# Looking embeddings up by columns of 32 samples from one joined table, instead of by tiles of 128 samples from 39 tables

### What is the reference?

```python
e = stack([tbl_f[ids[:, f]] for f in range(39)], axis=1)      # (512, 39, 16)
x = e
for W in (W0 (128, 39*39), W1 (128, 128*39)):                 # two interaction layers
    inter = (x[:, :, None, :] * e[:, None, :, :]).reshape(B, -1, 16)
    x = einsum('bid,hi->bhd', inter, W)
    outs.append(x.sum(axis=-1))
h = concatenate([outs[0], outs[1], dense_ctx], axis=1)        # (512, 272)
y = relu(relu(h @ W_top1 + b1) @ W_top2 + b2) @ W_top3        # (512, 1)
```

### What was edited?

- 32 fields are looked up with indirect DMAs from one joined table: a DMA takes 4 samples x 32 fields, so 8 make a column of 32 samples and there are 128 in all. The 7 other fields (1000 rows each) are done with one-hot matrices for all four tiles.
- The first three columns are put into `embT` by four partition-shifting copies on ScalarE and four on VectorE. Later columns are stored to DRAM (`store_rows`) and read back with fields on partitions (`load_x`), into three buffers; ScalarE and VectorE split them there (`split_x`). The transposes of the split tile on TensorE are gone.
- The rows for the diagonals are read back by tile (`load_emb`), split at step 10 of the tile, and stored with one DMA; the 32 diagonal loads of a tile stay. All of this is issued by SyncE, in the order shown.
- Column k is split at step 4(k-1), the first step of its predecessor, and its base row is picked one step later. Steps are one sequence over all 16 columns (`END` = 64), and grams of tile t start at step 16t + 14, 13, 12 or 11.
- W1 is loaded in three parts.

```diff
+NS = 7
+NL = F - NS
+LOOKUPS = B * NL // P
+PER_COL = LOOKUPS // ALL
+BUFS = 3
+DIRECT = BUFS
+G_START = [14, 13, 12, 11]
+G_STEPS = [(0, 2), (2, 3), (3, 5), (5, 6), (6, 8), (8, 10), (10, 11), (11, 13), (13, 14), (14, 16)]
+G_LAST = [(0, 2), (2, 4), (4, 6), (6, 8), (8, 10)]
+SPLIT_AT = 10
+LATE_COLS = 15
...
+def base_step(k):
+
+    return STEPS * (k - 1) + (1 if k <= LATE_COLS else 0)
+
+
+def split_step(k):
+
+    return base_step(k) - (1 if k <= LATE_COLS else 2)
...
+            def store_rows(k):
+
+                sp.wait_ge(looked_up[k], 16 * PER_COL)
+                sp.dma_start(bass.AP(rows_dram, k * CB * NL * D, [[D, P], [P * D, PER_COL], [1, D]]),
+                             rows_sb[:, k * PER_COL:(k + 1) * PER_COL, :]).then_inc(rows_stored[k], 16)
+
+            def load_x(k):
+
+                t, cols = k // COLS, slice(k * CB, (k + 1) * CB)
+                if k >= BUFS:
+                    sp.wait_ge(x_lo_done, k - BUFS + 1)
+                sp.wait_ge(small_stored[t], 16)
+                sp.dma_start(x_f[NL:F, k % BUFS, :].rearrange("f (s d) -> f s d", d=D),
+                             small_dram[cols, :, :].rearrange("s f d -> f s d")).then_inc(x_small_in[k % BUFS], 16)
+                if k >= DIRECT:
+                    sp.wait_ge(rows_stored[k], 16)
+                    sp.dma_start(x_f[0:NL, k % BUFS, :].rearrange("f (s d) -> f s d", d=D),
+                                 rows_dram[cols, :, :].rearrange("s f d -> f s d")).then_inc(x_in[k % BUFS], 16)
+
+            def load_emb(t):
+                for k in range(t * COLS, (t + 1) * COLS):
+                    sp.wait_ge(rows_stored[k], 16)
+                if t > 0:
+                    sp.wait_ge(emb_lo_done, 2 * t)
+                sp.dma_start(emb_rows[:, :], rows_dram[t * P:(t + 1) * P, :, :].rearrange("s f d -> s (f d)")
+                             ).then_inc(emb_in, 16)
+
+            def store_emb(t):
+                sp.wait_ge(emb_lo_done, 2 * (t + 1))
+                sp.dma_start(e_dram[t * P:(t + 1) * P, :, :], emb_split[:, :, :]).then_inc(emb_stored, 16)
+
+            def diagonals(t, c):
+                sp.wait_ge(emb_stored, 16 * (t + 1))
+                if t == 0:
+                    sp.wait_ge(diag_zero, c + 1)
+                else:
+                    sp.wait_ge(g_done, (t - 1) * SLOTS + NG * (c + 1))
+                for k in range(GB):
+                    rows = e_dram[t * P + c * CB:t * P + (c + 1) * CB, :, :].rearrange("(g k) d f -> k d g f", k=GB)
+                    sp.dma_start(e_diag[c][k * D:(k + 1) * D, k, :, :].bitcast(F32), rows[k, :, :, :]
+                                 ).then_inc(diag_in[c], 16)
...
+            store_small(0)
+            load_x(0)
...
+            store_rows(3)
+            load_x(3)
+            load_emb(0)
+            store_rows(4)
+            load_x(4)
...
             for t in range(TILES):
-                diagonals(t)
+                k = COLS * (t + 1)
+                store_emb(t)
+                diagonals(t, 0)
+                diagonals(t, 1)
+                if t < TILES - 1:
+                    store_rows(k + 1)
+                    load_x(k + 1)
+                diagonals(t, 2)
+                diagonals(t, 3)
+                if t < TILES - 1:
+                    store_rows(k + 2)
+                    load_x(k + 2)
+                    store_rows(k + 3)
+                    load_x(k + 3)
+                    load_emb(t + 1)
+                if t < TILES - 2:
+                    store_rows(k + 4)
+                    load_x(k + 4)
...
-            for t in range(TILES):
-                look_up(t)
+            pool.wait_ge(index_ready, 1)
+            for i in range(LOOKUPS):
+                pool.indirect_dma_start(
+                    rows_sb[:, i, :], None, tables,
+                    bass.IndirectOffsetOnAxis(ap=index_sb[:, i:i + 1], axis=0),
+                ).then_inc(looked_up[i // PER_COL], 16)
...
+            def split_x(k):
+
+                if k >= 2:
+                    act.wait_ge(sel_done, STEPS * (k - 1))
+                if k < DIRECT:
+                    act.wait_ge(looked_up[k], 16 * PER_COL)
...
+                else:
+                    act.wait_ge(x_small_in[k % BUFS], 16 * (k // BUFS + 1))
+                    act.wait_ge(x_in[k % BUFS], 16 * (k // BUFS))
+                    copy(embT[0:F, k % 2, :], x_f[:, k % BUFS, :]).then_inc(x_hi_done, 1)
...
+            for n in range(END):
+                k, s = divmod(n, STEPS)
+                if n + 1 < END:
+                    products_hi(n + 1)
+                if n in SPLIT_X_AT:
+                    split_x(SPLIT_X_AT[n])
+                if n > 0:
+                    for i in grams(n - 1):
+                        take_gram(i)
+                if n in BASE_AT:
+                    take_base(BASE_AT[n])
...
+                if n % SLOTS == SPLIT_AT:
+                    split_emb(n // SLOTS, 0)
+                    split_emb(n // SLOTS, 1)
```

More of the change, by code:

```diff
@@ L32 @@
          12500, 1000, 1000, 125000, 125000, 1000, 1250, 125000, 12500, 12500]
[L33 to L46, removed]
+ROWS_A, SPAN_A = 1000, 8
+KEYS_A = ROWS_A // SPAN_A
+NS = 7
+NL = F - NS
+FIELDS_A = [f for f in range(F) if SIZES[f] == ROWS_A][0:NS]
+ORDER = [f for f in range(F) if f not in FIELDS_A] + FIELDS_A
+WA = SPAN_A * D
+LOOKUPS = B * NL // P
+PER_COL = LOOKUPS // ALL
 LAST = STEPS - 1
@@ L87, in pair_tables @@
     return partner, left
[L90 to L94, removed]
-    return uses
[L98 to L114, removed]
@@ L117 @@
[L117 to L140, removed]
@@ L143, in part @@
[L143 to L154, removed]
+def base_step(k):
+    return STEPS * (k - 1) + (1 if k <= LATE_COLS else 0)
+def split_step(k):
+    return base_step(k) - (1 if k <= LATE_COLS else 2)
+BASE_AT = {base_step(k): k for k in range(1, ALL)}
@@ new lines, with t_uses, t_count, grams @@
+SPLIT_X_AT = {split_step(k): k for k in range(1, ALL)}
+TURN_AT = {STEPS * (k + 1) + (1 if k + 2 <= LATE_COLS else 0): k for k in range(ALL)}
+def t_uses():
+    uses = [("base", 0)]
+    for n in range(END + 1):
+        if n in BASE_AT:
+            uses.append(("base", BASE_AT[n]))
+        if n in TURN_AT:
+            uses.append(("xT", TURN_AT[n]))
+    return uses
+T_USES = t_uses()
+def t_count(use):
+    return T_USES.index(use) + 1
+def grams(n):
+    for t in range(TILES):
+        i = n - t * SLOTS - G_START[t]
+        pattern = G_STEPS if t < TILES - 1 else G_LAST
+        if 0 <= i < len(pattern):
+            return [t * SLOTS + g for g in range(*pattern[i])]
+    return []
@@ new lines, in layer2_at, with z_tile, build @@
+def layer2_at(n):
+    for t in range(TILES - 1):
+        i = n - t * SLOTS - G_START[t] - len(G_STEPS)
+        if 0 <= i < Z_STEPS:
+            return t, i * F // Z_STEPS, (i + 1) * F // Z_STEPS
+    return None
+def z_tile(n):
+    for t in range(TILES - 1):
+        if n == t * SLOTS + G_START[t] + len(G_STEPS) + Z_STEPS:
+            return t
+    return None
+def build(nc, small_ids, ids, first_rows, keys, tables_a, marks, dense3, sel, ident, w0a, w0b, w1, wt1, wt1d3, wt2, wt3, b1,
+          b2, tables, out):
@@ L217, in build @@
         prod_lo_flat = prod_lo[:, :, :, :].rearrange("p s a n -> p (s a n)")
[L218 to L221, removed]
+        hot = [prod_lo_flat[0:KEYS_A, i * NS * P:(i + 1) * NS * P] for i in range(3)] + [x1T_hi_flat[0:KEYS_A, 0:NS * P]]
+        apart = base_sb[0:KEYS_A, :, :].rearrange("p a n -> p (a n)")[:, 0:NS * P]
         w0a_sb = prod[:, 0, :, :].rearrange("p a n -> p (a n)")[:, 0:(CHUNKS + 1) * H]
@@ L267, in build @@
         small_a_in = sem("small_a_in")
-        small_b_in = sem("small_b_in")
-        looked_up = [[sem(f"looked_up{t}_{p}") for p in range(PARTS)] for t in range(TILES)]
+        looked_up = [sem(f"looked_up{k}") for k in range(ALL)]
+        small_stored = [sem(f"small_stored{t}") for t in range(TILES)]
+        rows_stored = [sem(f"rows_stored{k}") for k in range(ALL)]
+        x_in = [sem(f"x_in{i}") for i in range(BUFS)]
+        x_small_in = [sem(f"x_small_in{i}") for i in range(BUFS)]
+        rows_hi_done = sem("rows_hi_done")
+        rows_lo_done = sem("rows_lo_done")
+        x_hi_done = sem("x_hi_done")
+        x_lo_done = sem("x_lo_done")
+        emb_in = sem("emb_in")
         rows_ready = sem("rows_ready")
@@ L388, in selector @@
             def selector(c):
[L389 to L399, removed]
-                if q == 0:
-                    pe.wait_ge(emb_lo_done, count(tile, PARTS, PARTS))
-                    if tile > 0:
-                        pe.wait_ge(g_taken, count(tile, SLOTS, -3 * NG))
-                if q == 2:
-                    t_turn(tile, ("emb", 0))
-                if q == 3 and tile > 0:
-                    pe.wait_ge(embT_done, count(tile, 3, 1))
-                for k in range(4):
-                    mm = nc.tensor.transpose(emb_ps(tile, q)[0:SPLIT, k * P:(k + 1) * P],
```

(249 more changed lines are left out.)

628 lines of the change are left out of this document (204 added, 424 removed).

### What does the profiler show before the change?

How to read it: one execution, slowest core, us unless ns; L and a number is a source line. 1 busy time by engine, 2 the same in 40 slices (tenths; PEclk the granted TensorE clock), 3 DMA queues, 4 the chain that set the end, 5 groups by cost and what they waited for, 6 DMA issues and landing times.

```text
span 264.7 us, 3671 instructions
## 1 busy us (share of the span) xinstructions
PE 232.7 (88%) x1292; PEld 197.2 (75%) x1292; DVE 182.0 (69%) x210; ACT 164.2 (62%) x239; POOL 126.2 (48%) x118
## 2 busy tenths in 40 slices
PE   1898956967698999999899999998999999779996
PEld 1877653644386878898687889877788998669994
DVE  3486956697885789767779986678988669552200
ACT  5927514354549889624888963487898157789122
POOL 4778777887877787877778885000000000000000
PEclk9997967799779999999999999999999999999999
DMA  6996014222201332221033222002311100000000
GB/s 186 308 374 183 6 23 67 42 38 39 32 5 13 65 47 36 38 37 9 6 56 58 36 40 36 6 0 41 61 25 33 30 16 1 0 2 1 2 0 0
DMA packets 19559, 13.23 MB, mean 50 GB/s; under 512 B 13867, under 2 KB 18379, under 8 KB 19332
## 3 DMA queue, kind: packets, MB, share of 16 engines
q1 hardware_dynamic: 15892, 12.05, 18.5%
q0 software_dynamic: 3648, 0.94, 4.2%
HBM read 10.35 MB, written 2.62 MB: 49 GB/s over the span
## 4 chain that ended last, share of the span: by engine, by line
PE 64%; DVE 15%; ACT 13%; issue 5%; DMA 1%; SPq 0%; DVEq 0%; ACTq 0%
PE gz_ps L489 13%; PE x_ps L460 8%; ACT gram_sb L689 7%; PE x_ps L461 7%; PE x_ps L462 7%; PE sel_ps L441 6%; DVE prod_lo L869 4%; ACT prod_hi L689 3%; PE gz_ps L579 3%; PE gz_ps L479 3%; DVE gram_sb L989 2%; DVE prod L893 2%; PE gz_ps L481 2%; PE gz_ps L480 2%; PE t_ps L424 2%
## 5 line engine op out<-in xcount | busy, mean ns | idle before, releaser
L378 POOL DMA_INDIRECT emb<-tbl_dram,ids_sb x114 | 126.0, 1105 | 37.2 <-issue 34.5
L869 DVE TENSOR_TENSOR prod_lo<-prod,prod_hi 128x1024 fp32r<-128x1024 f32 x48 | 58.6, 1220 | 20.8 <-ACT prod_hi L689 20.8
L689 ACT ACTIVATE prod_hi<-prod 128x1024 fp32r<-128x1024 f32 x64 | 60.4, 948 | 19.5 <-DVE prod L893 17.9
L893 DVE TENSOR_TENSOR prod<-sel_ps,base_sb 128x1024 f32<-128x1024 f32 x48 | 58.5, 1221 | 10.2 <-PE sel_ps L441 8.7
L460 PE MATMUL x_ps<-prod_hi,w_hi 128*128 128x512 f32 x96 | 40.2, 419 | 7.0 <-DVE prod_lo L869 5.4
L689 ACT ACTIVATE gram_sb<-gz_ps 128x320 f32<-128x320 f32 x64 | 42.7, 775 | 4.5 <-PE gz_ps L481 4.4
L461 PE MATMUL x_ps<-prod_lo,w_hi 128*128 128x512 f32 x96 | 39.0, 406 | 0.0
L489 PEld LDWEIGHTS gz_ps<-gram_sb,w_sb 128*128 128x128 f32 x312 | 37.1, 192 | 2.4 <-ACT gram_sb L689 1.4
L462 PE MATMUL x_ps<-prod_hi,w_lo 128*128 128x512 f32 x96 | 38.8, 404 | 0.0
L489 PE MATMUL gz_ps<-gram_sb,w_sb 128*128 128x128 f32 x312 | 37.7, 276 | 0.1
L441 PE MATMUL sel_ps<-embT,sel_r 79*128 79x512 f32 x96 | 32.7, 424 | 2.5 <-DVE prod L893 2.5
(11 more groups left out here) (125 smaller groups left out, 299.8 us busy)
## 6 DMA issues: line engine op xcount, KB each, us to landing
e_dram<-emb_split SPq DMA_DIRECT2D x64, 40.0 KB
e_diag<-e_dram SPq DMA_DIRECT2D x128, 20.0 KB
w_sb<-w_dram SPq DMA_DIRECT2D x1, 2496.0 KB, 14.6
emb<-tbl_dram,ids_sb POOLq DMA_INDIRECT x114, 2.7
wt_sb<-wt_dram SPq DMA_DIRECT2D x2, 512.0 KB
gram_sb<-tables_a_dram SPq DMA_DIRECT2D x1, 640.0 KB, 4.2
gram_sb<-tables_b_dram SPq DMA_DIRECT2D x1, 640.0 KB, 6.5
prod<-w0a_dram SPq DMA_DIRECT2D x1, 448.0 KB, 7.1
```

Source lines behind the costliest of these rows:

```text
L378: pool.indirect_dma_start(emb[:, tile, f * D:(f + 1) * D], None, tables[f], bass.IndirectOffsetOnAxis(ap=ids_sb[:, tile * F + f:tile * F + ...
L689: return nc.scalar.activation(o, i, ACT.Copy)
L869: return nc.vector.tensor_tensor(o, whole, hi, ALU.subtract)
L893: nc.vector.tensor_tensor(prod[:, s, :, :], sel_ps[s % 2][:, :, :], base, ALU.mult).then_inc(mult_done, 1)
```

### How fast was the old version?

| what | value |
|---|---|
| median of 3 runs | 266.83 us (263.94 to 269.09) |
| profiled execution | 266.45 us |
| its span | 264.7 us |
| PE busy | 232.7 us (88%) |
| DVE busy | 182.0 us (69%) |
| ACT busy | 164.2 us (62%) |
| POOL busy | 126.2 us (48%) |
| granted TensorE clock, mean | 0.961 |

### What happened to the run time?

Change in run time: +7.2%.

The changed kernel takes 284.71 us (median of 4 runs, 282.74 to 285.23), the kernel before 265.6 us beside it (4 runs): a ratio of 1.072, with a 95% interval of 1.064 to 1.080. Some executions of a kernel are slow (over 1.5% above its fastest); a median in this document is of all runs and a ratio of the fast ones alone, so the two can differ by about 1%. The profiled execution took 282.74 us, its span is 280.9 us, 16.2 us more than before. The prediction was 286 us.

A forecast was written before the change was run, and what follows sets the result against it. Bound by late data from SyncE's in-order DMA queue: tile 0's split ends at about 63 us, three tiles take 46.5 + 11 us each, the tail 52 us, summing to 287 us; 286 us predicted, range 265 to 304.

The forecast's parts named there:

- a chain in SyncE's queue: SyncE's in-order DMA queue: behind a tile's split stand store, two diagonal columns, row store, loads, two more diagonal columns, store, loads.
- The stall of 11 us a tile: In each of three tiles, ScalarE, VectorE and TensorE stall about 11 us, as a column's data arrives after its split's place.
- The start: First product on TensorE: waits for eight lookups, not twenty-one, so products start about 18 us earlier, near 28 us.
- GpSimd keeps up: Lookups on GpSimd: a column's eight take 11.4 us, just under a column of compute (11.9 us).
- The price of the queue: SyncE's DMA queue: 0.65 us per diagonal issue, 10.45 us for 16 issues, and an estimated 3.5 us for a landing.
- The column after next: Its data arrives about 40 us after the end of a tile's split; its own split stands 28 to 29 us behind.
- this arithmetic for the last tile alone: Last tile: all diagonals in 27 us after its split's end, then 4 us of grams and 21 us to the end.
- The sum: Whole kernel: tile 0's split ends at about 63 us, three tiles of 46.5 + 11 us, tail 52 us: 287 us.

### Why was the prediction right in the number, and in which steps it was not?

The prediction gave 286 us, from a chain in SyncE's queue; 284.7 us was measured. The direction and the place (data that SyncE's in-order queue delivers late) held. The stall of 11 us a tile on which its sum rests did not occur; other waits, which it did not have, cost about as much. That the number came out so close is luck.

**The main cause.** The kernel is slower because work waits behind late data in queues that keep their order. The stretch from the base row of column 1 (the first selection of that column on TensorE) to the end is 30 us longer, more than the 13.8 us gained at the start. Without the 96 loads that fill the diagonals of tiles 1 to 3 (the grams then used those of tile 0) the net loss was gone: 267.3 us, a ratio of 1.006 to the kernel before where the changed kernel has 1.072. The whole computation, changed in one place at a time, shows two parts of like size. (1) The diagonals of tiles 2 and 3 start too late. The tile's embeddings are split at its step 10, and the grams (the products of x1 with the diagonals) stand two and one steps behind, with a store (about 3 us to land) and 8 issues of 0.46 to 0.50 us between them; TensorE waited 4.96 and 6.61 us. With these two splits moved to steps 8 and 6, and nothing else, the kernel took 271.5 us (ratio 1.021), and these waits shrank to 1.69 and 1.11 us. (2) ScalarE's order: a column's split stands ahead of the gram copies that free TensorE's buffers. TensorE waited 4.02 and 3.90 us where the column's rows are late themselves (columns 5 and 9), and 1.5 to 1.7 us behind the splits of four other columns. With the copies put ahead of the split the kernel took 275.4 us (ratio 1.017). The two edits were not run together, so that their gains add is not shown; they act in different stretches of the run (one in the last two, the other mostly in the first two). The diagonal loads left out and the column splits two steps earlier gave 262.2 us, 1 to 2% faster than the kernel before.

**What is left.** Even that kernel needs 8 us more than the one before from the base row of column 1 to the end (223.9 against 215.7 us). Part of it is seen in the trace of every variant: TensorE waits 0.9 to 2.7 us for the split at the base rows of columns 2, 3 and 4, where the kernel before has no such wait. And with the loads left out and the splits earlier there is one wait of 8.1 us at column 5. No run removed these waits.

**The start.** Predicted: eight lookups in place of twenty-one, products 18 us earlier, near 28 us. Measured: the first product at 30.87 us against 46.27 us, 15.4 us earlier. The mechanism was right, the gain 3 us too high. By the base row of column 1 the gain is 13.8 us: splitting column 1 for `embT` took four small copies on ScalarE and four on VectorE, and TensorE waited 1.87 us for it.

**GpSimd keeps up.** Right: 128 lookups of 1.14 us with 0.30 us between them. The stores of the rows of columns 8 and 12 were issued (at 106.43 and 155.41 us) as soon as their lookups had ended, but no engine waited for them. The lookups of the late columns 5 and 9 had run by 73.2 and 118.2 us, their stores were issued at 78.40 and 133.08 us, right behind 16 diagonal loads.

**The price of the queue.** Mis-sized twice: an issue of a diagonal cost 0.46 to 0.55 us, not 0.65; the transfers of a column landed in 2.4 us, not 3.5. The 3.5 us had come from a mean of 49 ns a packet in the kernel before, whose packets hold 758 bytes on average; here they hold 299 bytes and took 21 ns. The column after next, said to arrive 40 us behind the tile's split, arrived after 26 to 29 us (in tile 0 the split ended at 65.3 us and column 6's load was issued at 92.10 us), and nothing waited for it: its split came at 96.67 us. So the stall of 11 us that the sum had in each tile does not exist in that form. The next column did come late in two tiles, but ScalarE stood only 2.2 us for it.

**What filled the gap.** A stretch was 6 to 9 us longer than before. The prediction looked for the loss at the columns and had not asked which later work stands behind the split on ScalarE, nor compared the split of tiles 2 and 3 with their own grams. It had this arithmetic for the last tile alone (all diagonals 27 us behind the split), where it needed the first column's diagonals; for all of them 20.6 us were measured (230.31 to 249.18 us and 1.7 us of landing). From the last store of split embeddings to the end it took 50.6 us, predicted 52.

**The sum.** Predicted 63 + 3 x 57.5 + 52 = 287.5 us, and 286 was stated. Measured by the stores of the split tiles: 66.1, then 55.7, 52.6 and 55.9, then 50.6 us, together 280.9 us of span. The tiles took 54.7 us on average, 8.2 us above the 46.5 us that the prediction gave them without a stall, so 8.2 us of other waits stand where it had 11 us. Too much stall in the middle, too little at the start: a right number that is weaker evidence than it looks.

**The clock.** Not in the prediction. TensorE's granted clock was half (1.2 GHz) for 51.2 us in all, against 20.5 us before, of which none after 77 us. At each of the four long waits, during it or right after, it fell for 3.4 to 6.9 us. This goes with the waits: without the diagonal loads of tiles 1 to 3 there is no half clock after 114 us. A wait then costs more than its own length: with the splits of tiles 2 and 3 moved, their two waits were 8.8 us shorter together and the two stretches 13.5 us; the half clock in those stretches went but for the first 1.2 us.

**Order and issue time.** The Trainium skill, "Perfetto Trace Analysis", section on the TensorE instruction, says that ScalarE's, VectorE's and GpSimd's queues are strictly first in, first out, while TensorE's reorders a little. This case agrees for ScalarE: a gram ready before 81 us was copied at 83.55 us, behind a split that waited for a transfer, and moving the copies gave the times above. The Trainium skill, "DMA: Bandwidth & Descriptors", section "Issuing engines are not separate DMA queues", says that issuing from several engines saves the sequencer's issue time alone, usually small beside the transfer. For one diagonal load this holds (0.46 to 0.55 us of issue, 1.7 us to landing), but not for the row of them: 16 issues take 7.3 to 8.8 us, and the last lands 1.7 us after its issue. Issuing from a second engine was not tried.

### What carries over to other kernels?

When a change puts a wait for a transfer into an engine's order, list what stands behind that wait and who waits for it: the price is often paid by work that has nothing to do with the late data. Compare, for each tile, the step at which data is handed over with the step at which it is used, in store, landing and issue times; a schedule that shortens this distance from tile to tile fails in the last ones. And a predicted total that comes true proves little: check the terms one by one against the trace.

### What did the runs show of the hardware?

- The cost of an issue in SyncE's queue differed with the transfer's form and did not follow its pieces: 0.65 us for a diagonal load to partitions 8 apart from one contiguous block, 0.46 to 0.55 us for one of the same 20 KB to neighbouring partitions from a source in 64 pieces, 0.30 us for the 64 KB column load in 1,024 pieces of 64 bytes. Which difference in form sets the cost was not tested.
- 64 KB in pieces of 64 bytes, read or written, landed in 2.4 us, against 1.7 us for 20 KB in pieces of 320 bytes and 3.0 us for the 640 KB store of a tile.
- Waits of 3.2 to 8.1 us on TensorE came with 3.4 to 10.2 us at half clock, which in all cases but one began while TensorE was still waiting.
